# Second layer of a two-layer convolution kernel: order of nine products, of their sums and of the convolution

**Profile.** The page is one execution under the profiler, slowest core; times in us unless marked ns, Lnnn a source line. Parts: engine busy times, 40 slices in busy tenths (PEclk is TensorE's granted clock), DMA queues, the critical chain, the costliest instruction groups (busy, mean ns, idle before and its releaser), DMA issues.

```text
span 840.2 us, 19581 instructions; the slowest of 8 cores (832.7 to 840.2 us)
## 1 busy us (share of the span) xinstructions
PE 710.7 (85%) x7951; PEld 371.5 (44%) x7951; DVE 666.4 (79%) x773; ACT 468.7 (56%) x908; POOL 622.3 (74%) x438
## 2 busy tenths in 40 slices
PE   5988989898989874557988998899889988898886
PEld 2767777677767763112323332233323323332332
DVE  0798887877888886688989898989898888888950
ACT  2898999999999984243334434443444344323221
POOL 1467677777776785188788988898889888888880
PEclk8698899999999997555999999999999999999999
DMA  8733343433332120165677777777776777777761
GB/s 193 233 112 108 103 116 117 152 105 116 103 116 54 53 67 14 28 121 103 126 156 146 158 144 151 152 151 149 141 164 141 149 140 163 141 150 141 156 141 51
DMA packets 32724, 105.56 MB, mean 126 GB/s; under 512 B 4355, under 2 KB 4858, under 8 KB 30714
## 3 DMA queue, kind: packets, MB, share of 16 engines
q0 software_dynamic: 14256, 51.12, 32.4%
q1 hardware_dynamic: 18090, 52.97, 22.5%
q10 hardware_dynamic: 288, 0.21, 0.1%
HBM read 36.13 MB, written 16.78 MB: 63 GB/s over the span
## 4 chain that ended last, share of the span: by engine, by line
PE 29%; DVE 28%; ACT 20%; issue 16%; POOL 4%; DMA 1%; DVEq 0%; SPq 0%; ACTq 0%; POOLq 0%
DVE work L1030 13%; PE bank L542 12%; ACT work L689 6%; DVE bank L1030 4%; PE bank L527 4%; PE bank L446 4%; ACT work L663 3%; PE bank L514 3%; DVE work L909 3%; DVE work L1038 3%; ACT work L792 2%; ACT work L670 2%; PE bank L478 2%; ACT work L628 2%; ACT work L676 2%
## 5 line engine op out<-in xcount | busy, mean ns | idle before, releaser
L1030 DVE TENSOR_TENSOR work<-bank,image 128x1024 f32<-128x1024 f32 (+1 forms) x264 | 307.2, 1200 | 60.1 <-PE bank L514 60.0
L1241 POOL TENSOR_TENSOR work<-work 128x1024 f32<-128x1024 f32 (+1 forms) x99 | 249.1, 2517 | 61.9 <-DVE work L1038 58.6
L542 PE MATMUL bank<-image,l1c 64*64 64x512 f32 x2304 | 282.8, 595 | 0.0
L446 PE MATMUL bank<-work 128*64 128x128 f32 (+1 forms) x2304 | 152.7, 282 | 30.8 <-ACT work L689 29.5
L514 PE MATMUL bank<-work,sel_sf 54*64 54x512 bf16 x1170 | 113.8, 410 | 53.5 <-DVE work L1030 24.3
L689 ACT ACTIVATE work<-work 128x1024 f32<-128x1024 f32 x128 | 134.6, 1051 | 23.8 <-DVE work L909 16.9
L446 PEld LDWEIGHTS bank<-work 128*64 128x64 f32 x2304 | 127.9, 146 | 43.7 <-ACT work L689 36.1
L542 PEld LDWEIGHTS bank<-image,l1c 64*64 64x64 f32 x2304 | 83.1, 133 | 99.7 <-issue 84.5
L909 DVE TENSOR_TENSOR work<-l0c,bank 128x1024 f32<-128x1024 f32 x98 | 116.1, 1200 | 8.0 <-PE bank L446 7.1
L514 PEld LDWEIGHTS bank<-work,sel_sf 54*64 54x64 bf16 x1170 | 32.4, 107 | 187.3 <-DVE work L1030 93.1
L1231 POOL DMA_DIRECT2D work<-work x99 | 94.7, 957 | 21.3 <-DVE work L1030 18.1
(11 more groups left out here) (116 smaller groups left out, 883.0 us busy)
## 6 DMA issues: line engine op xcount, KB each, us to landing
work<-work POOLq DMA_DIRECT2D x96, 512.0 KB, 4.8
out<-work SPq DMA_DIRECT2D x64, 256.0 KB, 4.1
image<-in_x SPq DMA_DIRECT2D x15, 1024.0 KB, 6.4
work<-in_xt SPq DMA_DIRECT2D x51, 256.0 KB, 3.5
work<-in_xt SPq DMA_DIRECT2D x17, 288.0 KB, 3.9
image<-in_x SPq DMA_DIRECT2D x4, 256.0 KB, 6.9
work<-work POOLq DMA_DIRECT2D x3, 256.0 KB, 3.6
l1c<-in_l_const SPq DMA_DIRECT2D x1, 571.5 KB
```

Source lines behind the costliest of these rows:

```text
L446: mm = pe.matmul(low_ps[m % 2][C * s:C * s + C, out_lo:out_hi], xt_sb[:, NG * q + j, s, :], moving[s][:, lo:hi], start=(j == 0), stop=(j = ...
L542: mm = pe.matmul(conv_ps[C * h:C * h + C, s, :], wconv_sb[C * s:C * s + C, t, :], Y[C * s:C * s + C, r0:r0 + 2, dx:dx + W], start=False, s ...
L1030: dve.tensor_tensor(dst.rearrange("p (r w) -> p r w", w=W), spread.rearrange("p (r w) -> p r w", w=W), E[:, r0:r0 + rows_of(i), dx:dx + W] ...
L1241: pool.tensor_tensor(a, a, prod[DMA_PAIRS[k][0]][:, 0:n], ALU.add).then_inc(pool_done, 1)
```

**Timings so far.**

| what | value |
|---|---|
| median of 3 runs | 842.21 us |
| profiled execution, its own time | 842.03 us |
| its span on the slowest core | 840.2 us |
| busy: PE, DVE, ACT, POOL | 85%, 79%, 56%, 74% of the span |
| VectorE products (L1030), idle ahead of them | 60.1 us, of which 60.0 us ended by TensorE's spreads (L514) |
| GpSimd sums of pairs (L1241), idle ahead of them | 61.9 us, of which 58.6 us ended by VectorE's sum of two products (L1038) |
| first product of layer 1 begins | 349.91 us |
| granted TensorE clock, 440 to 800 us | 1.00 of full speed |

**Task.**

```python
# x: (8, 64, 256, 256), sf: 9 spatial filters a pixel, cf: 9 a channel
out = 0
for t in range(9):
    u, v = t // 3, t % 3
    out = out + xp[:, :, u:u + H, v:v + W] * cf[:, :, t, None, None] * sf[:, t:t + 1]
out = where(out >= 0, out, 0.1 * out)
out = conv3x3(out, Wc) + bc          # 64 -> 64 channels
return x + out
```

**Patch.** The products that VectorE sums itself are now taps 0 and 1 instead of 4 and 5; the pairs for the DMA are taps (2, 3), (4, 5) and (7, 8), and the product added alone is tap 6. GpSimd adds the first two pair sums of a step, and then the single product, in the next step; the third pair sum still comes after the next step's first DMA issue. TensorE spreads one filter at a time with about one tap of convolution between two spreads. The convolution of a block begins at the end of the step two later and goes on in the step after that, and the last block has PSUM banks of its own, so that its residual does not wait for ScalarE. ScalarE takes the convolution out before it keeps the next filters and applies the leaky function.

```diff
-DMA_PAIRS = ((0, 1), (2, 3), (6, 7))
-CHAIN = (4, 5)
-LAST_TAP = 8
+DMA_PAIRS = ((2, 3), (4, 5), (7, 8))
+CHAIN = (0, 1)
+LAST_TAP = 6
-FREED_AT = {0: 1, 2: 2, 8: 3, 6: 4}
+FREED_AT = {2: 1, 4: 2, 6: 3, 7: 4}
-LAG = 3
+LAG = 2
...
+        def conv_bank(b):
+            return conv_ps if b + 1 < NB else last_conv_ps
...
             def residual(b):
-                if b:
+                if b < 0:
+                    return
+                if b and b + 1 < NB:
                     pe.wait_ge(out_done, b)
...
                 if t == 0:
-                    residual(b)
+                    pe.wait_ge(y_done, b + 1)
+                if t == 3:
                     pe.wait_ge(y_done, b + 2)
...
             for i in range(NS):
-                b, f = i - LAG, i // 2 + 1
-                opens = i % 2 == 0 and f < NF
-                if opens:
-                    filters(f)
+                before, b, f = i - LAG - 1, i - LAG, i // 2 + 1
+                even = i % 2 == 0
                 spread_filter(i, 0)
+                conv_taps(before, 3 if even else 2)
                 spread_filter(i, 1)
-                conv_taps(b, 0, 1)
+                conv_taps(before, 4 if even else 3)
                 spread_filter(i, 2)
-                spread_filter(i, 3)
-                conv_taps(b, 2, 3)
...
+                if even:
+                    if f < NF:
+                        filters(f)
+                    conv_taps(before, 5)
+                    spread_filter(i, 3)
+                    conv_taps(before, 6)
+                    spread_filter(i, 4)
+                    if f < NF:
+                        turn_filters(f)
+                    spread_filter(i, 5)
+                    conv_taps(before, 7)
+                    spread_filter(i, 6)
+                    conv_taps(before, 8)
+                    spread_filter(i, 7)
+                    if i + 1 < NS:
+                        turn_split(i + 1)
+                    residual(b)
+                    spread_filter(i, 8)
+                    conv_taps(b, 0, 1)
+                else:
+                    conv_taps(before, 4, 5)
...
+            conv_taps(NB - 2, 2, 3, 4, 5, 6, 7, 8)
+            residual(NB - 1)
+            conv_taps(NB - 1, 0, 1, 2, 3, 4, 5, 6, 7, 8)
...
@@ ScalarE, in step i
-                if i:
-                    leaky(i - 1)
-                if more and even:
-                    filt_square(f)
                 if i < len(NORM["act"]):
                     normalise(i)
                 if more and even:
+                    filt_square(f)
                     filt_sqrt(f)
                     filt_epsilon(f)
+                if i > LAG:
+                    final(i - LAG - 1)
                 if i + 1 < NS:
                     stack_keep(i + 1)
-                if i >= LAG:
-                    final(i - LAG)
+                if i:
+                    leaky(i - 1)
...
@@ VectorE, in step i
                 tap(i, 0)
                 tap(i, 1)
-                tap(i, 2)
+                add(i, CHAIN[1])
                 if more and not even:
                     split_residue(f)
+                tap(i, 2)
                 tap(i, 3)
                 if more and not even:
                     split_last(f)
                 tap(i, 4)
                 tap(i, 5)
-                add(i, 5)
+                if more and even:
+                    square_sum(f)
                 tap(i, 6)
+                if more and even:
+                    filter_reciprocal(f)
                 tap(i, 7)
                 if more and even:
-                    square_sum(f)
+                    filter_normalise(f)
                 tap(i, 8)
-                if more and even:
-                    filter_reciprocal(f)
-                if more and even:
-                    filter_normalise(f)
...
@@ GpSimd
             for i in range(NS + 1):
                 if i:
+                    add_pair(i - 1, 0)
+                    add_pair(i - 1, 1)
                     add_last(i - 1)
                 if i < NS:
                     sum_pair(i, 0)
                 if i:
                     add_pair(i - 1, 2)
                 if i < NS:
                     sum_pair(i, 1)
-                    add_pair(i, 0)
                     sum_pair(i, 2)
-                    add_pair(i, 1)
```

More of the change, by code:

```diff
@@ L204, in build @@
         conv_ps, small_ps = psum[:, 4:6, :], banks[5]
+        last_conv_ps = psum[:, 1:4:2, :]
         bsc_ps = banks[4][:, 0:1]
@@ L526, in residual @@
                         r0 = SR * b + 2 + 2 * h
-                        mm = pe.matmul(conv_ps[C * h:C * h + C, s, :], ident32_sb[C * s:C * s + C, C * s:C * s + C],
+                        mm = pe.matmul(conv_bank(b)[C * h:C * h + C, s, :], ident32_sb[C * s:C * s + C, C * s:C * s + C],
                                        E[C * s:C * s + C, r0:r0 + 2, 1:1 + W], start=True, stop=False)
@@ L541, in conv_tap @@
                         r0 = SR * b + 2 * h + dy
-                        mm = pe.matmul(conv_ps[C * h:C * h + C, s, :], wconv_sb[C * s:C * s + C, t, :],
+                        mm = pe.matmul(conv_bank(b)[C * h:C * h + C, s, :], wconv_sb[C * s:C * s + C, t, :],
                                        Y[C * s:C * s + C, r0:r0 + 2, dx:dx + W],
@@ L602, in _ @@
-                conv_taps(b, 2, 3)
[L603 to L613, removed]
-                    turn_split(i + 1)
[L615 to L618, removed]
+                if even:
[19 more added lines that the diff above has]
+                    conv_taps(before, 4, 5)
+                    spread_filter(i, 3)
+                    conv_taps(before, 6)
+                    spread_filter(i, 4)
+                    conv_taps(before, 7)
+                    spread_filter(i, 5)
+                    conv_taps(before, 8)
+                    spread_filter(i, 6)
+                    turn_split(i + 1)
+                    spread_filter(i, 7)
+                    residual(b)
+                    conv_taps(b, 0)
+                    spread_filter(i, 8)
+                    conv_taps(b, 1, 2)
@@ L791, in final @@
                     act.wait_ge(stored[b % OSLOTS], 32 * (b // OSLOTS))
-                act.activation(stage[:, b % OSLOTS], conv_ps, ACT.Identity, bias=bconv_c).then_inc(out_done, 1)
+                act.activation(stage[:, b % OSLOTS], conv_bank(b), ACT.Identity, bias=bconv_c).then_inc(out_done, 1)
             act.dma_start(mlpc[:, :], mlp).then_inc(mlp_in, 16)
@@ L864, in _ @@
                 if more and even:
+                    filt_square(f)
                     filt_sqrt(f)
                     filt_epsilon(f)
+                if i > LAG:
+                    final(i - LAG - 1)
                 if i + 1 < NS:
                     stack_keep(i + 1)
-                if i >= LAG:
-                    final(i - LAG)
+                if i:
+                    leaky(i - 1)
             leaky(NS - 1)
-            for b in range(NS - LAG, NB):
+            for b in range(NB - 2, NB):
                 final(b)
```

**Forecast.** A GpSimd-VectorE loop was taken to bound layer 1 at 28.4 us per two steps, against 28.37 before; 4.7 us less at the end gave 837.5, plus 0.5 for small waits: 838 us, range 831 to 855.

**After the run.** The kernel now needs 3.1% more time.

The changed kernel takes 868.09 us (median of 5 runs, 864.2 to 870.01) against 841.74 us before: a ratio of 1.031, 95% interval 1.0285 to 1.0332, slower by 26 us. The profiled execution took 864.2 us, its span on the slowest core is 862.4 us.

A forecast was written before the change was run, and what follows sets the result against it.

The forecast's parts named there:

- TensorE held the steps before and would be freed: Layer 1: VectorE idles 60 us ahead of its products, for spreads stuck behind filter turns and convolution; the change frees them.
- a loop between GpSimd and VectorE: Layer 1 steps: 11.6 us from product 8 to product 7's freed buffer, 14.0 with two products; 28.4 us per two steps.
- the head of the loop: Start of the loop sum: 0.1 us from the end of product 8 to GpSimd's issue of pair (7, 8).
- The steady state does not move: Layer 1 steps: GpSimd takes what TensorE gives, so two steps need 28.4 us, against 28.37 before.
- the accumulating transfers stay in time: GpSimd's pair sums: the 11.6 us to the freed buffer counted only issues, sums and gaps of 0.1 to 0.14 us.
- The prediction's way to the slow side: Loop as floor: closer DMA sums, or a late spread behind a residual, add 0.4 us to 32 steps, 851 us; slower 0.25.
- the end: Behind the last full product 8: 31.5 us before; tap 3 of block 30 begins at 12.8, end at 26.8, 4.7 us less.

**Why the prediction was wrong.**

**The outcome.** The change made the kernel slower by 26 us, 868.1 against 841.7 us, where 838 us with a range to 855 had been forecast. The main cause is a collision on the DMA engines. GpSimd has three pairs of products in each step summed by accumulating DMA transfers, and in the new order of TensorE and ScalarE the 512 KB of stores of a finished block leave among them: in every other step 0.1 to 0.4 us before the first transfer, in the steps between 2.0 us behind it and 0.9 us before the second. The DMA engines are then full for ten microseconds, the transfers land after a median of 6.5 us instead of 4.8, and GpSimd's first two sums of a step wait for them. Holding only the stores back, in the otherwise unchanged new kernel, brought the landings to 4.9 us and the time to 851.9 us: its ratio to before is 1.011 where the change's is 1.031, so about 2.0% of 842 us, or 17 us of the 26, are the stores' new time. Halving the transfers took the wait away in another manner and gave 844.2 us.

The Trainium skill's page "DMA: Bandwidth & Descriptors", section "Issuing engines are not separate DMA queues", states that DMAs begun by ScalarE, SyncE or GpSimd run on the same 16 DMA engines and interleave. The traces agree: with the stores, which SyncE issues, leaving 0.09 us before GpSimd's first transfer, that one took 7.5 us and the next 7.4, and with the stores held back the median is 4.9 us. With the order of products, sums and transfers alone the stores left beside the third transfer, and that one took 7.6 us.

**Right: TensorE held the steps before and would be freed.** The forecast had VectorE idle for spreads stuck behind convolution. VectorE's waits for its spreads, 37.3 us from 420 to 740 us, became 16.5 us.

**Right: a loop between GpSimd and VectorE takes that gain.** The forecast had the loop from product 8 through an issue, two pair sums, the single sum, an issue, the third pair sum and products 7 and 8, as 28.4 us for two steps. With the landings in time it measured 28.75 us (stores held back) and 28.71 us (halved transfers). With the transfers halved and the single sum cut to 32 columns the kernel fell to 813 us. The 0.3 us that were missed lie at the head of the loop: the third pair's issue begins 0.3 us behind the end of product 8, where the sum had 0.1, and that twice in two steps. "The steady state does not move" was therefore short as well: with the stores held back the 31 steps took 445.1 to 445.3 us on the cores that kept their clock, and 445.3 to 446.1 us with the order of products, sums and transfers alone, against 440.1 to 441.5 us before. So the loop costs about 5 us.

**The step that failed: that the accumulating transfers stay in time.** The sum held no term for a landing at all. The prediction's way to the slow side named transfers issued closer together, gave them 0.4 us a step for 851 us, and left them out of the sum. The steps really took 24.2 us more over 31, or 0.78 us each, and most of it had another reason: closeness alone kept no sum waiting, since with the stores held back the transfers, issued the same 2.9 and 3.1 us apart, land after 4.9 us. So did those of the new order of products, sums and transfers alone, with TensorE's order of before and the stores at another moment (850.9 us). What should have been asked is when the hand-over of a finished block lets its stores go, and what else leaves then. The new orders of ScalarE and TensorE were in the diff, and the prediction did not cost what they do to the stores. Both bear on it: of two hand-overs in a row, ScalarE waited 1.78 us for TensorE's last convolution tap before the one, and made the other straight behind the filters' square root. Which of the two orders moved the stores was not tried alone.

**Missed: the end.** A gain of 4.7 us was forecast behind the last full product 8, from tap 3 of block 30, the last but one, beginning 12.8 us behind that product. It measured 1.6 us of loss on the slowest core, 38.5 against 36.9 us. In the last step the convolution of block 29 stands behind spread 6, which waits for products and through them for GpSimd's sums; so block 30's taps began 12.2 us behind the last full product, and with tap 0. Three taps more at 0.88 us, less the 0.6 us by which they began earlier, are 2.0 us. The larger part goes with the clock: the nine taps of block 30 took 10.37 us on this core and those of block 31 took 9.88 us, where nine took 7.91 us before, together 4.4 us more. The granted clock was 0.78 in the last 42 us of that core, against 0.98 in the last 20 us before. Where the clock held, most of the gain came: with two of GpSimd's issues moved one sum ahead all cores of the profile had a mean clock of 0.93 to 0.94, and the stretch took 33.0 to 35.1 us, against 36.9 to 37.0 us before.

**Missed: the beginning.** The first step took 12.7 us on every core, against 11.9 before. The forecast did not count these 0.8 us.

**What stays open.** With the stores held back the kernel is still 1.1% slower than before. The loop's 5 us and the first step's 0.8 us are part of these 9. The rest goes with cores of lower clock: in one execution the 31 steps took 451 to 452 us at mean clocks of 0.89 and 0.90, beside 445 us at 0.92 to 0.94. No experiment fixed the clock, so its share is read from cores side by side and not shown by itself. Nor is it shown how the 17 us of the stores would come out with TensorE's old order.

**TensorE's new order with the old sums.** It had been expected to be as fast as before or faster. It took 934.6 us. The sum of squares stood behind product 7, ScalarE's hand-over behind that sum, and TensorE's residual behind the hand-over. With the filters' work two products earlier it took 881.7 us, in the profiled execution with all cores at a mean clock of 0.84 to 0.85. What is left of the loss goes with the clock: in other executions of that kernel cores that kept 0.92 to 0.93 spanned 832 to 838 us, as before the change. Why this order runs at a lower clock stays open. The loss of the change itself is not this one, for in the changed kernel the filters' work is early, and with TensorE's order untouched it took 844 us with halved transfers and 813 us with a short single sum as well.

**What to carry to other kernels.**

When a diff moves the instruction that releases a store, find out what else is issued at that moment and who waits for it: a store with slack can delay a transfer without any, here by up to 2.5 us a landing and 17 us in all. When an accumulated sum frees the buffer that the next step's last products need, add up that loop (issue, sums, issue, products) before anything else; it is a floor, and an instruction put into it is paid in every step: with two issues moved one sum ahead the kernel took 881.0 us. And where two engines wait for each other through a third, as TensorE's residual did for ScalarE's hand-over behind VectorE's sum of squares, half of a reordering can be far worse than the whole, 934.6 against 868.1 us (in part by the clock).

**What the runs showed of the hardware.**

- Accumulating transfers of 512 KB from SBUF to SBUF landed a median of 4.8 us after their issue before the change and 4.9 us with the stores held back, issued 2.9 us apart. They took 7.4 to 7.5 us when 512 KB of stores to HBM were issued 0.09 us before the first of them. The share of the DMA engines was at 1.0 for the ten microseconds between.
- A GpSimd sum of 1024 columns took 2.37 us behind another sum, 2.65 to 2.70 behind an issue, and 2.97 between two issues. Halving the bytes of the transfers left that as it was (2.63 to 2.68 behind an issue).
- The granted TensorE clock often fell in pairs of cores. In one execution of the kernel with TensorE's order alone, cores 0 and 1 had a mean of 0.868 and 0.867, cores 2 and 3 0.820 and 0.821, cores 4 and 5 0.817 and 0.831, cores 6 and 7 0.895 and 0.893. Their spans went with it: 901 to 905, 932 to 933, 931 to 932 and 885 to 889 us. In the changed kernel it was 0.84 from 740 to 820 us (0.81 from 760 to 830 us) on cores 4 and 5, and 1.00 (the level of 2.4 GHz) from 740 to 820 us on the other six; nine taps took 9.88 us at the end of core 4, and 8.10 us at the end of core 6. In other executions it fell on a whole die: with two issues moved ahead, cores 0 to 3 had 0.79 once, cores 4 to 7 0.93, and the die's slowest core spanned 886 us beside 879.
- The Trainium skill's page "TensorE: Matmul & The Clock Gate", Part 1, names a level of 13/16 of 2.4 GHz, or 0.81, that a current limiter sets for a whole die. The stretch from 760 to 830 us on cores 4 and 5 agrees with the level; but it shows it for two cores of a die and not for the other two, so there the measurement decides.
